# Clearing two padded attention operands by on-chip transfers instead of two memsets

### What does this kernel compute?

```python
# block 0 (one head)
h = rmsnorm(x, norm1_w) * (1 + scale) + shift        # scale, shift from cond @ film1_w
x = x + softmax(Q @ K.T * 128**-0.5) @ V @ proj_w + proj_b
h = film(rmsnorm(x, norm2_w), cond, film2_w, film2_b)
x = x + gelu(h @ mlp_w1 + mlp_b1) @ mlp_w2 + mlp_b2
# block 1 (16 heads of 8 channels, padding mask)
h = layernorm(x) * (1 + scale_msa) + shift_msa       # scale, shift, gate from silu(c) @ ada_w.T
attn = where(mask, q @ k.T * 8**-0.5, -1e9)
x = x + gate_msa * (softmax(attn) @ v @ proj_w.T + proj_b)
h = layernorm(x) * (1 + scale_mlp) + shift_mlp
x = x + gate_mlp * (gelu_tanh(h @ fc1_w.T) @ fc2_w.T)
```

### Which lines change?

Neither engine clears a padded buffer any more. POOL clears `hid[1]`, a quarter of the size of one padded buffer, at the place where it cleared `k_pad`. SyncE then issues two transfers behind all its input loads, each of which reads `hid[1]` four times over and writes one whole padded buffer. The mask rows, which SyncE sends next, and the GELUs of group 1, which overwrite `hid[1]`, wait for both transfers.

```diff
             # SyncE, behind the loads of x and of the weights
-            sp.wait_ge(s["pad_zero"], 2)
+            zeros = hid[1][:].rearrange("p f b n -> p (f b n)")
+            sp.wait_ge(s["zero_ok"], 1)
+            for to in (q_pad, k_pad):
+                sp.dma_start(to[:].rearrange("p t b n -> p t (b n)"), zeros.unsqueeze(1).broadcast_to((128, 4, B * N)))\
+                    .then_inc(s["pad_zero"], 16)
+
+            sp.wait_ge(s["pad_zero"], 32)
             sp.wait_ge(s["aug_ok"], 3)
             sp.dma_start(aug_rows.rearrange("k b n -> b k n"), aug[:]).then_inc(s["aug_out"], 16)
...
             # ScalarE, stage b
             affine("b_", 1, 1, bank(4))
+            act.wait_ge(s["pad_zero"], 32)
             gelus("b_", 1, ACT.Gelu, "cols0", COL["mlp_b1"], 0)
...
             # VectorE, start
             v.memset(spare[:], 0.0).then_inc(s["spare_ok"], 1)
-            v.memset(q_pad[:].rearrange("p t b n -> p (t b n)"), 0.0).then_inc(s["pad_zero"], 1)
...
             # GpSimd, start
             p.memset(aug[:, 2, :], 1.0).then_inc(s["aug_ok"], 1)
-            p.memset(k_pad[:].rearrange("p t b n -> p (t b n)"), 0.0).then_inc(s["pad_zero"], 1)
+            p.memset(hid[1][:].rearrange("p f b n -> p (f b n)"), 0.0).then_inc(s["zero_ok"], 1)
```

More of the change, by code:

```diff
@@ L141, in build @@
             ident_ok half_ok spare_ok stats_ok film_mm film_one film_ok silu_e silu_one silu_ok
-            ada_mm ada_ok gate_ok  wvp_mm wvp_ok bias_ok bcol_ok pbias_ok pad_zero aug_ok aug_out aug_in maskb_ok c_vinit
+            ada_mm ada_ok gate_ok  wvp_mm wvp_ok bias_ok bcol_ok pbias_ok zero_ok pad_zero aug_ok aug_out aug_in maskb_ok c_vinit
             a_pow a_xn a_xb a_T a_h a_Q a_K a_V a_qT a_kT a_v a_S a_max a_exp a_PT a_pT a_PV a_rden a_res
```

### What did one profiled run look like?

One profiled execution on the slowest core, in us unless ns is written; L12 is line 12 of the kernel. 1 busy time (PEld: TensorE's weight loads), 2 busy tenths in 40 slices (PEclk: granted clock), 3 DMA queues, 4 the chain that ended last, 5 costly groups with the idle time before them and its releaser, 6 DMA issues.

```text
span 216.6 us, 5569 instructions
## 1 busy us (share of the span) xinstructions
PE 182.4 (84%) x2218; PEld 136.3 (63%) x2218; DVE 123.2 (57%) x349; ACT 109.7 (51%) x235; POOL 103.6 (48%) x163
## 2 busy tenths in 40 slices
PE   0339999999699975899899899988887896799994
PEld 0335877686385872657777777866665462396693
DVE  5958379977004256445577778776678034184223
ACT  2024676863676330156667765665556374646410
POOL 8599965998604378300155426331631131696000
PEclk9999999999999996589999999999999698579999
DMA  5980000023602400211012102200000000001102
GB/s 140 406 331 0 0 2 5 17 54 110 290 0 45 52 5 2 48 40 17 5 46 48 14 6 53 53 5 6 2 8 5 3 0 0 3 0 48 46 6 97
DMA packets 4261, 10.91 MB, mean 50 GB/s; under 512 B 652, under 2 KB 1244, under 8 KB 3932
## 3 DMA queue, kind: packets, MB, share of 16 engines
q1 hardware_dynamic: 3772, 8.83, 14.0%
q10 hardware_dynamic: 464, 1.73, 2.1%
HBM read 7.24 MB, written 1.09 MB: 38 GB/s over the span
## 4 chain that ended last, share of the span: by engine, by line
PE 76%; DVE 10%; ACT 9%; issue 3%; POOL 1%; ACTq 0%; POOLq 0%
PE ps L291 14%; PE ps L281 14%; PE ps L345 9%; PE ps L326 7%; PE ps L362 7%; PE ps L239 4%; ACT shared L616 4%; DVE q_pad L698 3%; PE ps L227 3%; ACT hT L543 3%; DVE nm L858 2%; PE ps L303 2%; PE ps L306 2%; PE ps L382 2%; PE ps L265 2%
## 5 line engine op out<-in xcount | busy, mean ns | idle before, releaser
L858 DVE TENSOR_REDUCE nm<-ps 128x8 f32<-128x1024 f32 x32 | 37.6, 1218 | 11.1 <-PE ps L326 11.1
L616 ACT ACTIVATE shared<-ps 128x1024 f32<-128x1024 f32 x32 | 31.1, 1022 | 14.8 <-PE ps L345 14.8
L281 PE MATMUL ps<-hT,W 128*128 128x512 f32 x64 | 32.6, 649 | 3.0 <-ACT hT L543 1.7
L1024 POOL TENSOR_TENSOR gated<-attn,gate 128x128 f32<-128x128 f32 x16 | 7.3, 457 | 54.3 <-ACT attn L633 54.3
L939 POOL TENSOR_TENSOR rstd<-var_eps,half 128x4 f32<-128x4 f32 x16 | 16.4, 1023 | 33.0 <-DVE var_eps L721 15.0
L291 PE MATMUL ps<-W,hid 128*128 128x128 f32 x256 | 30.6, 280 | 0.4 <-DVE xs L818 0.4
L291 PEld LDWEIGHTS ps<-W,hid 128*128 128x128 f32 x256 | 30.1, 197 | 1.1 <-issue 1.1
L583 ACT ACTIVATE hid<-ps,W 128x512 f32<-128x512 f32 x32 | 21.3, 688 | 16.9 <-PE ps L281 16.8
L326 PEld LDWEIGHTS ps<-k_pad,q_pad 32*128 32x128 f32 x512 | 16.9, 195 | 12.6 <-issue 12.1
L543 ACT ACTIVATE hT<-ps,shift,scale 128x128 f32<-128x128 f32 x48 | 18.1, 465 | 11.9 <-PE ps L227 11.9
L326 PE MATMUL ps<-k_pad,q_pad 32*128 32x128 f32 x512 | 19.9, 293 | 4.5 <-ACT shared L616 4.5
(11 more groups left out here) (111 smaller groups left out, 309.7 us busy)
## 6 DMA issues: line engine op xcount, KB each, us to landing
gate<-gates SPq DMA_DIRECT2D x1, 2048.0 KB, 7.0
xs<-x SPq DMA_DIRECT2D x4, 256.0 KB, 9.2
gate<-mask ACTq DMA_DIRECT2D x1, 1024.0 KB, 9.6
q_pad<-apT SPq DMA_DIRECT2D x16, 64.0 KB
k_pad<-apT SPq DMA_DIRECT2D x16, 64.0 KB
W<-weights SPq DMA_DIRECT2D x1, 768.0 KB, 11.8
out<-xs SPq DMA_DIRECT2D x3, 256.0 KB, 2.3
W<-weights SPq DMA_DIRECT2D x1, 512.0 KB, 10.6
```

Of the source, the lines that this page charges most:

```text
L281: mm(ps[:, h_bank + f, :], w(w1, C, C * f), hT[g % 2][:], start=True, stop=True).then_inc(s[p + "M1"], 1)
L616: a(pT[b % 2][:, 2 * e:2 * e + 2], ps[:, 4 * e:4 * e + 2, :].rearrange("n r (t q) -> n r t q", t=4), ACT.Exp, scale=HD ** -0.5).then_inc(s ...
L858: v.tensor_reduce(nm[b % 2][:, 8 * e:8 * e + 8], ps[:, 2 * e:2 * e + 2, :].rearrange("n r (t k) -> n (r t) k", t=4), AX.X, ALU.max, negate ...
```

### How long did it take before?

| | |
|---|---|
| timed, median of 3 | 215.33 us (212.16 to 218.17) |
| profiled execution, span | 216.6 us |
| PE busy | 182.4 us, 84% of the span |
| DVE busy | 123.2 us, 57% |
| ACT busy | 109.7 us, 51% |
| POOL busy | 103.6 us, 48% |
| moved by transfers | 10.91 MB, mean 50 GB/s |
| share of the chain that ended last | PE 76%, DVE 10%, ACT 9% |

### Did it help?

New time over old: 0.9837, so faster.

| | before | after |
|---|---|---|
| timed, median | 213.75 us of 4 (211.32 to 218.17) | 208.01 us of 4 (207.94 to 214.62) |
| ratio after to before | | 0.9837, 95% interval 0.9801 to 0.9872 |
| profiled execution, span | 216.6 us | 206.0 us (timed 207.97 us) |
| mean granted clock of TensorE in it, as a share of full speed | 0.944 | 0.992 |

The change makes the kernel faster by 1.6%. Runs of one and the same kernel differ by some 7 us with the clock that TensorE was granted, and the two profiled executions had different clocks, so their spans (216.6 and 206.0 us) must not be subtracted; the ratio leaves out runs with a low clock.

What follows compares the result with a forecast made beforehand. The prediction took the start to be bound by VectorE's memset of the padded q, and the chain from the first transposes on to be nearly all TensorE. Sum: 215.3 - 3.1 = 212.2 us, transfers costing nothing; range 209.0 to 215.5 us.

Steps and rivals of the forecast that it cites:

- The start of the sum: Whole kernel: the time before the change, taken as 215.3 us, from which the gain of 3.1 us was subtracted.
- The range: Whole kernel: 209.0 to 215.5 us around the forecast of 212.2, as executions before alone spread over 6 us.
- The gain at the start: First statistics to transposes, without VectorE's memset: 3.6 us gained for group 0, at most 3.3 us for group 1.
- The lead moves on as a block: From the first transposes on: the chain is nearly all TensorE, so the start's gain should move the rest forward.
- the queueing on GpSimd: At the start: some queueing on GpSimd, with which the gain of 3.3 us at most was taken as 3.1 us.
- The transfers cost nothing: Two added transfers, 8.4 MB at about 410 GB/s, end near 35 us, 13 us before group 1's GELUs need them.

### Why was the prediction wrong, although its mechanism held?

Predicted were 212.2 us, with a range of 209.0 to 215.5; measured were 208.0 us. The main cause of the gain is that VectorE's memset of the padded q, which held up the first statistics until 9.44 us, is off the chain of waits. With this memset alone replaced by a transfer, the kernel took 208.7 us in the one run at a granted clock of 0.992, where before took 211.3 at that clock; with GpSimd's memset alone replaced it took 211.3 us, no gain.

- **The start of the sum: here it failed.** The forecast was 215.3 - 3.1, with the median of three runs of before (212.16, 215.33, 218.17 us) as its start. In 25 further runs the kernel before took 211.0 to 211.5 us at a granted clock of 0.992 and 218.3 to 218.7 us at 0.944, and 215.29 us at 0.960. The clock of the run of 215.33 us itself is not on record, but by its time it carried some 4 us of lost clock, while three of the four runs after had 0.992. From 211.3 the same gain gives 208.2. The page of before, in which the clock falls to 5 to 8 tenths of full speed in slices 16 to 18 of 40 and in most of slices 32 to 36, showed such a loss, and the forecast did not ask how often it occurs.
- **The range: too high at its lower end.** It was justified by the spread of 6 us between the three runs then known. The fastest of them, 212.16 less 3.1, is 209.1, about the lower end of 209.0; by its time that run too had lost some clock (211.8 to 212.8 us at 0.976 in the later runs).
- **The gain at the start: right for group 0, too small for group 1.** The forecast took 3.6 us for group 0 and at most 3.3 for group 1, since its x was to land near 10.9 us. It put the landing of group 0's x at 5.8 us, although 0.72 + 4.9 is 5.6; its statistics started at 5.69. The statistics of group 1 started on its x at 10.33 us, and both groups gained 3.6 us at their transposes.
- **The lead moves on as a block: nearly.** It fell from 3.6 to 3.2 us by the MLP of block 0. There GpSimd's clearing of `vx`, a buffer for block 1's attention, now met an addition of 128 x 16 elements on VectorE, which took 1.85 us instead of 0.34. With this clearing held back until VectorE had gone on, the addition took 0.18 us and the up matmuls of group 1 started 0.7 us earlier, though the kernel's time did not fall (207.90 and 208.53 us at a clock of 0.983). That the forecast's 3.1 us came close to the 3.3 us measured at equal clock is therefore in part luck: the start gained more than it allowed, and what was lost later was not the queueing on GpSimd that it named.
- **GpSimd's own memset: left out.** The forecast spoke of VectorE's alone. With the padded k still cleared by GpSimd, the first power on GpSimd (the root of the normalisation, right behind the first statistics) waited for it until 8.47 us instead of 7.32, and some of the gain was missing: 0.4 us by the up matmuls of group 1 (48.10 against 47.73 us), 0.7 by the times (208.7 against 208.0 us, one run at equal clock). So the full lead at the start needs both memsets gone; what the second is worth in time is only roughly known.
- **The transfers cost nothing: right.** They ran at 420 GB/s (forecast 410), landed at 37.2 us (forecast 35) and left 11.5 us of slack (forecast 13). That they must be in time is shown by sending them twice: the first GELU of group 1 then waited until 69.2 us instead of 48.7, and the kernel took 230.7 us. While they run, engines keep their pace: the four scale-and-shift activations of a group take 1.5 us with them under way at 15.7 us, and 1.5 us behind them at 51.8. The Trainium skill, "SBUF — State Buffer", section "SBUF: two separate sides", says that transfers and engines use separate ports and cannot slow each other; the trace agrees.

### What carries over to other kernels?

Initialisation on an engine that heads the chain can go to the transfer engines when they are free and the data is needed late: here 8.4 MB at 420 GB/s, some 20 us of transfers behind the loads, for 3.3 us of time at equal clock. Look at every engine of the first chain at once: here, with VectorE's memset gone, GpSimd's was the next to head the chain, until 8.47 us. And before a forecast is summed, ask which granted clock its starting time had; a median of three runs can lie 4 us off, more than the whole change.

### What did the hardware show that was not expected?

- **Two transfers of the same shape at two rates.** With the two transfers sent twice, from the same cleared buffer to the same targets, the first pair ran at about 420 GB/s and the second, sent alone at 37.3 us, at about 280 with the transfer engines still busy for 7 to 9 tenths of the time. The Trainium skill, "SBUF — State Buffer", section "SBUF: two separate sides", gives about 436 GB/s as the peak of the ports that transfers use; the first pair comes near it and the second is well below. Whether the engines worked made no difference to this: the second pair moved 277 GB/s from 38 to 51 us, with TensorE, VectorE and GpSimd busy most of the time, and 281 from 52 to 68 us, with TensorE, VectorE and ScalarE idle. The cause stays open.
- **GpSimd's memset held up VectorE.** A 128 x 16 addition on VectorE took 1.85 us and ended at 27.92 us, together with a GpSimd memset that ended at 27.89; with the memset moved it took 0.18 us. In every other trace, where a memset ran beside it, it took 0.34 to 1.28 us and ended within 0.1 us of the end of a GpSimd memset. The Trainium skill, "SBUF — State Buffer", section "Who interferes with whom", says that VectorE in its two-port modes and GpSimd share one pair of ports, and that the later of the two "fully blocks"; the trace agrees that the addition did not end before the memset, but no trace shows which mode the addition ran in.
- **An early start that the clock took back.** Behind a gap of 3.7 us on TensorE near 80 us, products ran at the lower of its two levels (a granted clock of 0.50 from 82 to 84 us), and when the higher one came back differed from trace to trace: 32 products starting near 85 us took 1.17 us in the kernel after and 2.09 us in the one with the clearing of `vx` held back, which had been 0.7 us ahead and was 0.1 us ahead at 91 us.
- **A gap ahead of a memset.** In the kernel before, VectorE finished its first two small memsets at 0.88 us and shows nothing until 2.56 us, where its large memset begins; with GpSimd's memset taken away the gap was the same. What ended this gap is not known.
